# A Mamba-2 block with a feed-forward behind it: the head of the kernel worked by quarters of x, its loads reordered, and one half-projection moved ahead

## The diff under test

The head goes by quarters of x (two chunks of 128 tokens) instead of halves: squares, mean, root, norm and transposes each have a quarter as their unit. The loads are issued in another order, and the norm weights have a semaphore of their own. The first half of tile 0 is projected right after the first half of h, before the second half of x is transposed; it and the step projection wait for h tile by tile of the contraction. The step projection comes behind it. The copies into `h_own` move behind all high parts. The products that keep the clock up are 10 at the start and 5 between the first two quarters, where they were 18 and 7.

```diff
-IDLE_START, IDLE_HALF, IDLE_NORM, IDLE_TURN = 18, 7, 18, 4
+IDLE_START, IDLE_PAIR, IDLE_NORM, IDLE_TURN = 10, 5, 18, 4
...
         @block.sync
-            for i in range(4):
+            def load_x(i):
                 sp.dma_start(xs[:, 2 * i:2 * i + 2, :], x_v[:, 2 * i:2 * i + 2, :]).then_inc(x_loaded[i], 16)
-            sp.dma_start(norm_w_cols, norm_w).then_inc(small_loaded, 16)
-            sp.dma_start(dt_bias_col, dt_bias).then_inc(small_loaded, 16)
-            sp.dma_start(a_row[:, :], a_log.partition_broadcast(P)).then_inc(small_loaded, 16)
-            sp.dma_start(d_row[:, :], d_heads.partition_broadcast(P)).then_inc(small_loaded, 16)
-            sp.dma_start(dtw_raw, in_w[DT_ROW, :, :]).then_inc(dtw_loaded, 16)
...
+            load_x(0)
+            load_x(1)
+            sp.dma_start(norm_w_cols, norm_w).then_inc(norm_loaded, 16)
+            load_x(2)
             load_tile(0)
+            load_x(3)
+            sp.dma_start(dtw_raw, in_w[DT_ROW, :, :]).then_inc(dtw_loaded, 16)
+            load_tile(1)
+            sp.dma_start(dt_bias_col, dt_bias).then_inc(small_loaded, 16)
+            sp.dma_start(a_row[:, :], a_log.partition_broadcast(P)).then_inc(small_loaded, 16)
+            sp.dma_start(d_row[:, :], d_heads.partition_broadcast(P)).then_inc(small_loaded, 16)
             sp.dma_start(par[:, :, :], params).then_inc(par_loaded, 16)
             sp.dma_start(valid_cols, valid.partition_broadcast(P)).then_inc(valid_loaded, 16)
-            load_tile(1)
             load_tile(2)
...
         @block.gpsimd
-            for hf in range(2):
-                part = slice(4 * hf, 4 * hf + 4)
-                pool.wait_ge(xms_ready, hf + 1)
+            def root_x(i):
+                part = slice(2 * i, 2 * i + 2)
+                pool.wait_ge(xms_ready, i + 1)
                 nc.gpsimd.tensor_tensor(rstd_x[:, part], sum_sq[:, part], minus_halves[:, part], ALU.pow).then_inc(xrstd_ready, 1)
-            pool.wait_ge(dtw_hi, 1)
-            nc.gpsimd.tensor_tensor(flat(w_lo[:, dtw_slot, :, :]), dtw_raw, flat(w_hi[:, dtw_slot, :, :]).bitcast(F32),
-                                    ALU.subtract).then_inc(dtw_lo, 1)
...
+            for i in range(3):
+                root_x(i)
             split_lo(0)
+            root_x(3)
+            pool.wait_ge(dtw_hi, 1)
+            nc.gpsimd.tensor_tensor(flat(w_lo[:, dtw_slot, :, :]), dtw_raw, flat(w_hi[:, dtw_slot, :, :]).bitcast(F32),
+                                    ALU.subtract).then_inc(dtw_lo, 1)
             split_lo(1)
             split_lo(2)
...
         @block.scalar
-            act.wait_ge(small_loaded, 64)
+            for i in range(3):
+                squares(i)
+            split_hi(0)
+            act.wait_ge(norm_loaded, 16)
+            for j in range(K_TILES):
+                norm_hi(j)
+            squares(3)
             act.wait_ge(dtw_loaded, 16)
             nc.scalar.activation(flat(w_hi[:, dtw_slot, :, :]), dtw_raw, ACT.Copy).then_inc(dtw_hi, 1)
-            split_hi(0)
-            for j in range(2 * K_TILES):
-                hf, t = j // K_TILES, j % K_TILES
-                if j == K_TILES:
-                    split_hi(1)
-                act.wait_ge(xT_done, j + 1)
-                if hf:
-                    nc.scalar.activation(h_own[:, t, :], x_bank[j % 4][:, HALF - C_COLS:], ACT.Copy,
-                                         scale=norm_w_cols[:, t:t + 1]).then_inc(own_ready, 1)
-                nc.scalar.activation(h_hi[:, t, hf * HALF:(hf + 1) * HALF], x_bank[j % 4][:, :], ACT.Copy,
-                                     scale=norm_w_cols[:, t:t + 1]).then_inc(hhi_ready, 1)
+            for j in range(K_TILES, 2 * K_TILES):
+                norm_hi(j)
+            split_hi(1)
+            for t in range(K_TILES):
+                act.wait_ge(hlo_ready, K_TILES + t + 1)
+                nc.scalar.activation(h_own[:, t, :], x_bank[t][:, HALF - C_COLS:], ACT.Copy,
+                                     scale=norm_w_cols[:, t:t + 1]).then_inc(own_ready, 1)
+            act.wait_ge(small_loaded, 48)
...
         @block.vector
+            for i in range(2):
+                mean_squares(i)
+                norm_tokens(i)
+            mean_squares(2)
+            for j in range(K_TILES):
+                norm_lo(j)
+            mean_squares(3)
+            norm_tokens(2)
+            dve.wait_ge(x_loaded[3], 16)
+            nc.vector.tensor_scalar(acc[:, :], xs[:, PRE, :], 2.0, None, ALU.mult).then_inc(acc_started, 1)
+            dve.wait_ge(acc_started, 1)
+            norm_tokens(3)
+            for j in range(K_TILES, 2 * K_TILES):
+                norm_lo(j)
...
         @block.tensor
-            def three_passes(out_ap, lhs, rhs, n_k):
+            def three_passes(out_ap, lhs, rhs, n_k, arrived=None):
                 products = [(a, b, i) for i in range(n_k) for a, b in ((0, 0), (0, 1), (1, 0))]
                 for j, (a, b, i) in enumerate(products):
+                    if arrived is not None and not a:
+                        pe.wait_ge(hlo_ready if b else hhi_ready, arrived + i + 1)
                     ins = nc.tensor.matmul(out_ap, lhs[a](i), rhs[b](i), start=j == 0, stop=j == len(products) - 1)
...
+            def turn_x(i):
+                for t in range(K_TILES):
+                    for c in (2 * i, 2 * i + 1):
+                        if t == 0:
+                            pe.wait_ge(xn_ready, c + 1)
+                        if i == 2 and c == 4:
+                            pe.wait_ge(hlo_ready, t + 1)
+                        ins = nc.tensor.transpose(x_bank[t][:, c % 4 * P:c % 4 * P + P], xs[:, c, t * P:t * P + P], ident[:, :])
+                    if i % 2:
+                        ins.then_inc(xT_done, 1)
...
+            turn_x(0)
+            keep_clock(IDLE_PAIR)
+            turn_x(1)
+            project(0, 0)
+            turn_x(2)
+            turn_x(3)
+            pe.wait_ge(dtw_lo, 1)
+            project_dt(0)
+            project_dt(1)
             for k in range(N_TILES):
-                project(k, 0)
+                if k:
+                    project(k, 0)
```

More of the change, by code:

```diff
@@ L243, in build @@
         x_loaded = [sem(f"x_loaded{i}") for i in range(4)]
+        norm_loaded = sem("norm_loaded")
         small_loaded = sem("small_loaded")
@@ L606, in _, with squares @@
         def _(act):
[L608 to L613, removed]
-            act.wait_ge(small_loaded, 64)
+            def squares(i):
+                act.wait_ge(x_loaded[i], 16)
+                for c in (2 * i, 2 * i + 1):
+                    nc.scalar.activation(u_t[:, c % 2 * 512:c % 2 * 512 + 512], xs[:, c, :], ACT.Square,
+                                         accum_out=sum_sq[:, c:c + 1]).then_inc(xsq_ready, 1)
+                    if c:
+                        act.wait_ge(xsq_ready, c)
             def split_hi(n):
@@ L624, in split_hi, with norm_hi @@
                   .then_inc(whi_ready, 1)
+            def norm_hi(j):
+                hf, t = j // K_TILES, j % K_TILES
+                act.wait_ge(xT_done, j + 1)
+                nc.scalar.activation(h_hi[:, t, hf * HALF:(hf + 1) * HALF], x_bank[j % 4][:, :], ACT.Copy,
+                                     scale=norm_w_cols[:, t:t + 1]).then_inc(hhi_ready, 1)
+            for i in range(3):
[5 more added lines that the diff above has]
+            squares(3)
             act.wait_ge(dtw_loaded, 16)
             nc.scalar.activation(flat(w_hi[:, dtw_slot, :, :]), dtw_raw, ACT.Copy).then_inc(dtw_hi, 1)
-            split_hi(0)
-            for j in range(2 * K_TILES):
-                hf, t = j // K_TILES, j % K_TILES
-                if j == K_TILES:
-                    split_hi(1)
-                act.wait_ge(xT_done, j + 1)
-                if hf:
-                    nc.scalar.activation(h_own[:, t, :], x_bank[j % 4][:, HALF - C_COLS:], ACT.Copy,
-                                         scale=norm_w_cols[:, t:t + 1]).then_inc(own_ready, 1)
-                nc.scalar.activation(h_hi[:, t, hf * HALF:(hf + 1) * HALF], x_bank[j % 4][:, :], ACT.Copy,
-                                     scale=norm_w_cols[:, t:t + 1]).then_inc(hhi_ready, 1)
+            for j in range(K_TILES, 2 * K_TILES):
[6 more added lines that the diff above has]
+            act.wait_ge(small_loaded, 48)
             nc.scalar.activation(a_row[:, :], a_row[:, :], ACT.Exp).then_inc(sp_act, 1)
@@ L857, in _, with mean_squares, norm_tokens, norm_lo @@
         def _(dve):
-            def mean_squares(hf):
-                dve.wait_ge(xsq_ready, 4 * hf + 4)
-                part = sum_sq[:, 4 * hf:4 * hf + 4]
+            def mean_squares(i):
+                dve.wait_ge(xsq_ready, 2 * i + 2)
+                part = sum_sq[:, 2 * i:2 * i + 2]
                 nc.vector.tensor_scalar(part, part, 1.0 / D_MODEL, EPS, ALU.mult, ALU.add).then_inc(xms_ready, 1)
-            def norm_tokens(hf):
-                dve.wait_ge(xrstd_ready, hf + 1)
-                for c in range(4 * hf, 4 * hf + 4):
```

(18 more changed lines are left out.)

## What the kernel has to compute

```python
h = x * rsqrt(mean(x * x) + EPS) * norm_w              # 1024 tokens, 512 wide
proj = h @ in_proj_w.T                                 # gate, hidden, B, C, dt
gate, hBC, dt = split(proj)
hid, B, C = split(silu(causal_conv(hBC, conv_w, conv_b)))   # 4 taps
dt = softplus(dt + dt_bias)                            # 128 heads
A = -exp(A_log)
# scan over chunks of 128 tokens: Y_diag within the chunk, Y_off from the states before it
y = (Y_diag + Y_off) + Dp * hid
yg = y * silu(gate)
y = yg * rsqrt(mean(yg * yg, by group) + EPS) * gnorm_w
x = layernorm(x + (x + y @ out_proj_w.T))
x = layernorm(x + ffn(x))                              # gated, int weights with scales
```

## Where the time went without the edit

| | |
|---|---|
| time, median of 3 runs | 784.39 us (783.82 to 786.02) |
| the profiled execution's own time | 782.89 us |
| its span, slowest core | 781.2 us (all cores 778.0 to 781.2) |
| TensorE busy | 749.7 us, 96% |
| VectorE busy | 515.3 us, 66% |
| ScalarE busy | 501.8 us, 64% |
| GpSimd busy | 447.2 us, 57% |
| TensorE busy from 0 to 7.4 us / 7.4 to 21.6 us / 21.6 to 40 us | 5.88 / 8.02 / 18.23 us |
| granted clock in these three stretches | 1.00 / 0.88 / 1.00 |
| granted clock, mean of a core | 0.988 to 0.994 |

### Its profile

How to read it: one execution, slowest core, us unless ns; L and a number is a source line. 1 busy time by engine, 2 the same in 40 slices (tenths; PEclk the granted TensorE clock), 3 DMA queues, 4 the chain that set the end, 5 groups by cost and what they waited for, 6 DMA issues and landing times. The chain is left out here.

```text
span 781.2 us, 12112 instructions; the slowest of 8 cores (778.0 to 781.2 us)
## 1 busy us (share of the span) xinstructions
PE 749.7 (96%) x4374; PEld 645.2 (83%) x4374; DVE 515.3 (66%) x763; ACT 501.8 (64%) x807; POOL 447.2 (57%) x323
## 2 busy tenths in 40 slices
PE   6999999999999999999999999999999999996896
PEld 5778888888888888888888888888888888886784
DVE  2688666567665876677756866677756776578533
ACT  4857667584948567585839576666748585757440
POOL 3233866576655775675736765585747756478300
PEclk9999999999999999999999999999999999999999
DMA  7421053535362245335253326225353525115920
GB/s 199 130 94 45 27 109 101 103 82 119 81 125 68 63 74 134 69 81 123 81 122 81 75 62 146 62 64 122 82 121 83 105 61 132 41 31 133 333 99 13
DMA packets 36571, 75.69 MB, mean 97 GB/s; under 512 B 4512, under 2 KB 5024, under 8 KB 36512
## 3 DMA queue, kind: packets, MB, share of 16 engines
q1 hardware_dynamic: 36512, 74.92, 39.5%
HBM read 74.57 MB, written 0.33 MB: 96 GB/s over the span
## 5 line engine op out<-in xcount | busy, mean ns | idle before, releaser
L900 DVE SCALAR_TENSOR_TENSOR conv<-proj,par,conv 128x1023 f32<-128x1023 f32 (+2 forms) x216 | 276.6, 1281 | 109.7 <-ACT conv L672 104.6
L1148 PE MATMUL proj<-h_hi,w_hi 128*128 128x512 f32 x584 | 235.1, 403 | 1.1 <-DVE conv L900 0.9
L507 POOL TENSOR_TENSOR w_lo<-w_raw,w_hi 128x512 fp32r<-128x512 f32 x72 | 94.2, 1308 | 241.2 <-ACT w_hi L623 241.2
L1148 PE MATMUL proj<-h_hi,w_lo 128*128 128x512 f32 x584 | 230.9, 395 | 0.0
L1148 PE MATMUL proj<-h_lo,w_hi 128*128 128x512 f32 x584 | 230.6, 395 | 0.0
L672 ACT ACTIVATE conv<-proj,par 128x1024 f32<-128x1024 f32 x72 | 86.7, 1204 | 117.4 <-PE proj L1148 117.4
L528 POOL TENSOR_TENSOR hs_lo<-hs_f,hs_hi 128x896 fp32r<-128x896 f32 x63 | 135.7, 2153 | 5.1 <-ACT hs_hi L706 5.0
L1148 PEld LDWEIGHTS proj<-h_hi,w_lo 128*128 128x128 f32 x584 | 109.6, 188 | 26.4
L1148 PEld LDWEIGHTS proj<-h_hi,w_hi 128*128 128x128 f32 x584 | 109.7, 188 | 24.4 <-issue 1.7
L1148 PEld LDWEIGHTS proj<-h_lo,w_hi 128*128 128x128 f32 x584 | 109.9, 188 | 22.1
L678 ACT ACTIVATE conv<-conv 128x1024 f32<-128x1024 f32 x72 | 76.3, 1059 | 68.8 <-DVE conv L900 68.6
(11 more groups left out here) (166 smaller groups left out, 1162.3 us busy)
## 6 DMA issues: line engine op xcount, KB each, us to landing
w_raw<-in_w SPq DMA_DIRECT2D x72, 256.0 KB, 5.4
g_raw<-in_w SPq DMA_DIRECT2D x64, 256.0 KB, 4.3
wo_raw<-out_w SPq DMA_DIRECT2D x60, 256.0 KB, 3.5
f_raw<-w_ffn SPq DMA_DIRECT2D x11, 768.0 KB, 11.8
decay<-cs_rows SPq DMA_DIRECT2D x16, 512.0 KB, 8.3
xs<-x SPq DMA_DIRECT2D x4, 512.0 KB, 6.7
w_c<-in_w SPq DMA_DIRECT2D x8, 256.0 KB, 5.4
w_raw<-out_w SPq DMA_DIRECT2D x4, 256.0 KB, 7.2
```

The costliest lines, as they stand in the source:

```text
L507: nc.gpsimd.tensor_tensor(flat(w_lo[:, n % SPLIT_SLOTS, :, :]), w_raw[:, n % RAW_SLOTS, :], flat(w_hi[:, n % SPLIT_SLOTS, :, :]).bitcast(F ...
L900: nc.vector.scalar_tensor_tensor(dst[:, back:], src[:, 0:TOKENS - back], tap_col(g, ct, TAPS - 1 - back), dst[:, back:], ALU.mult, ALU.add)\
L1148: ins = nc.tensor.matmul(out_ap, lhs[a](i), rhs[b](i), start=j == 0, stop=j == len(products) - 1)
```

## A guess before measuring

TensorE, busy 96% of the span, was taken to bound the kernel. Of its 5.4 us gain only VectorE's taps' 3.1 us (33.62 - 30.5) would count: 784.4 - 3.1 = 781.3 us, range 779.0 to 783.3.

## Timing with the edit

New time over old: 0.9959, so close to no change.

The changed kernel takes 781.06 us (median of 5 runs, 780.81 to 781.94) against 784.39 us before: a ratio of 0.9959, 95% interval 0.9941 to 0.9976. That is 3.3 us, or 0.4%. The prediction was 781.3 us.

A forecast was written before the change was run, and what follows sets the result against it.

The forecast's parts named there:

- the first tap: Tile 0's first tap on ScalarE, after the step's logarithms: forecast near 30.5 us instead of 33.62 us, a 3.1 us gain.
- the first high part: Start of h's high parts in the head: forecast near 11.5 us, against 17.7 us before.
- The chain behind the step: ScalarE's exp, logarithms and first tap, then VectorE's taps: forecast to pass 3.1 us of TensorE's 5.4 us.
- the second half's norms: Second half of x: squares, root, norm and split one after another, last low part near 22 us; norms not sized separately.
- The last low part: End of the second half of x's path through squares, root, norm and split: forecast near 22 us.
- the last exp: The step's last exp on ScalarE, 3.6 us before the logarithms end: forecast near 26.9 us instead of 29.35 us.
- The idle stretch of TensorE: In the head, about 13.6 to 16.5 us: the first tile's first half was to fill this TensorE idle time.
- TensorE's clock: Slower case: half clock at the projections makes two halves of 12 products cost 5.6 us more, 786.9 us; slower 0.06.

## Looking back

### Why the prediction was right, and what its sum left out

The prediction was 781.3 us with a range of 779.0 to 783.3; the kernel took 781.06 us against 784.39 us before (ratio 0.9959, 0.9941 to 0.9976). The direction, the size and the place where the gain is limited were right. Two effects that decide whether the gain appears at all were not in the sum. That the time came within 0.3 us of the forecast is partly luck: the interval allows any gain from 1.9 to 4.6 us, the step that the sum counts, the first tap, gained 2.5 us where 3.1 us were forecast, and the mean span of the profiled executions fell by 1.8 us.

**The main cause.** The head ends 2.5 us earlier: the first tap of tile 0 starts at 30.81 us instead of 33.31 us in the mean of the eight cores, and what stands behind it follows (the first sums over tokens at 47.31 instead of 49.86 us). The cause is the order of the loads: the weights of tile 0 and of the step no longer make ScalarE wait, and the first high part of h starts at 12.5 instead of 16.3 us (at 14.7 us with the new order of loads alone, the rest by the quarters). This becomes a gain only where GpSimd's splits of the weights are kept off VectorE's norms and TensorE keeps its full clock. The new order of loads put alone into the old kernel made it slower, 785.9 us (ratio 1.0019). With one wait more, which holds the splits back until x is normed, it took 781.7 us (0.9968, 0.9957 to 0.9980), with the first tap at 31.55 us. So 1.8 of the 2.5 us need neither the quarters nor the moved half; the changed kernel's head is another 0.7 us shorter, and the times do not tell the two kernels apart, as their intervals overlap. The new quarters and the moved half with the old order of loads were slower than before, 787.2 us (1.0033). Loads and quarters without the moved half gave 784.5 us (0.9993), since the clock fell. All three together gave 781.1 us.

**The chain behind the step: right.** It was said that TensorE would win 5.4 us, and that ScalarE's chain (step, exp, logarithm, first tap) and VectorE's taps behind it would let only 3.1 us of them through. In the mean of the eight cores TensorE ended tile 0 4.55 us earlier and tile 1's taps started 2.55 us earlier. ScalarE's wait for TensorE ahead of the first tap (0.65 us) was gone on every core, and TensorE's wait for the taps grew from 0.3 to 1.5 us. The first tap gained 2.5 us. So the limit was named rightly and the gain was put 0.6 us too high: 0.3 us because the sum started from one core's 33.62 us, where the mean is 33.31 us, and 0.3 us because the first tap came at 30.8 us in the mean and not at 30.5 us (31.9 us on the worst core).

**The terms that were mis-sized: the first high part and the second half's norms.** The start of the high parts was put at 11.5 us and came at 12.5 us in the mean (11.55 us on the best cores, 13.54 us on the worst). The two norms of the last quarter took 1.66 us, where two norms beside no split take 0.88 us, on every core, for they meet GpSimd's split of the step weights. The last low part, forecast near 22 us, came at 23.1 us. The later steps were forecast with some room, so that the last exp was only 0.4 us late (27.3 instead of 26.9 us) and the first tap 0.3 us: errors that cancel in part.

**The idle stretch of TensorE: misread.** The prediction put the first tile's first half into a stretch from 13.6 to 16.5 us in which TensorE idled before. In the kernel before, on the core that was read, it transposed x until 14.96 us and ran warming products until 16.7 us; it stood still from there to 19.3 us:

```profile
13.05 1.91 PE L1169 MATMUL misc<-ident,xs 128*128 128x128 f32 x8
14.76 1.94 PE L1154 MATMUL proj<-ones 128*128 128x128 f32 x14
...
19.34 1.22 PE L1169 MATMUL turn<-ident,xs 128*128 128x128 f32 x8 [2.64 <-DVE h_lo L881]
```

The forecast for the half itself held all the same: its first product starts at 13.5 us in the mean, because the new head brings h and the weights by then.

**VectorE's norms and GpSimd's splits: not in the sum.** With the loads alone in the new order the weights are there before x is normed, three splits (1.28 to 1.45 us each) fall on four norms, and the four take 4.62 us instead of 1.67 us. Holding GpSimd back with one wait brought 1.67 us again, the first tap from 35.5 to 31.55 us and the time from 785.9 to 781.7 us (ratios 1.0019 and 0.9968, whose intervals are far apart). That is 3.9 us at the first tap from this collision, with the low clock behind it. The changed kernel avoids most of it by program order: GpSimd splits tile 0 after the third root, while VectorE waits for the first high part, and the step weights after the fourth. The kernel before has the collision on four of its eight cores, whose four norms take 2.69 to 3.73 us, and there the first tap comes 17.1 to 19.3 us after the first high part, where it comes after 15.9 us on the other four. The wait was not run with the old order of loads, so what it would give alone is open.

What the Trainium skill says in "SBUF — State Buffer", section "Who interferes with whom", fits this: VectorE in a two-port mode, which `tensor_scalar` can enter, and GpSimd share one pair of ports, and whichever starts first holds it for the whole instruction. The trace agrees: with the loads alone in the new order three norms of one core take 1.41 to 1.49 us each where one takes 0.48 us alone, and each ends 0.28 us after a split has ended (splits at 16.93, 18.34 and 19.74 us, norms at 17.21, 18.62 and 20.02 us). The low parts, which read one operand from PSUM, stay at 0.74 us beside the splits.

**TensorE's clock: named as the risk, seen from the wrong side.** The prediction's way to a slower kernel was that the clock would be half when the projections came, 786.9 us. In the changed kernel the granted clock was 1.00 from 16 to 24 us on all cores (1.00 is 2.4 GHz, 0.50 is 1.2 GHz). But the risk was real: with the moved half taken out again, TensorE was busy 0.74 of the 4 us from 12 to 16 us on one core and was granted 0.50 after it, and the step's second evacuation came at 27.6 instead of 25.9 us in the mean. Twelve warming products in that place brought the clock to 1.00, the evacuation to 26.0 us and the time from 784.5 to 782.5 us (ratios to the kernel before 0.9993 and 0.9977, whose intervals overlap). So by the traces the moved half gives twice. Counted from the first high part, the first tap comes after 20.4 us with the place empty, after 19.1 us with the warming products and after 18.4 us with the moved half: 1.3 us as work that keeps the clock, and 0.7 us as work that is done early. The sum held only the second. The Trainium skill, "TensorE: Matmul & The Clock Gate", section "What's actually happening", calls the throttled state the default, which activity releases; these stretches agree with it: the granted clock was 0.50 behind the empty place and 1.00 behind the filled one.

**What is open.** In the profiled executions the mean span fell by 1.8 us only, where the first sums were 2.55 us earlier and the time of the slowest core fell by 3.3 us. Between 726 and 740 us seven of the eight cores show a clock of 0.88 after the change, and three of the eight show 0.88 or 0.97 before; the one core with 1.00 after the change needs 729.4 us from the first sums to the end, the others 730.8 to 731.1 us. So up to 1.6 us seem to be taken by the clock near the end. Whether an earlier head leads to this more often, or it is chance of one execution, was not tried: in the other kernels of this study it fell on two to seven cores. Which core has its x late (first squares at 4.3 to 6.7 us before, 4.5 to 6.3 us after) changes from run to run as well.

### What to carry to other kernels

Loads that land earlier start other engines earlier, so ask what those will run beside: here the splits of GpSimd met the norms of VectorE and turned a gain into a loss, and one wait that orders them gave 781.7 us on the old structure, a ratio of 0.9968 where the whole rewrite gave 0.9959, which the times do not tell apart. Where the head has a hole on TensorE, put real work of the main stream into it; it counts twice, once as work done and once as clock kept for what follows. Compare heads by the mean over the cores of one late landmark, here the first tap, since the page shows a single core and its x may be 2 us late. Count it from an early landmark as well: in the changed kernel the first tap comes 18.35 to 18.37 us after the first high part on all eight cores, and in the kernel before after 15.9 to 19.3 us, and such a spread points at a collision.

### What the runs showed of the hardware

- Four norms of 128x512 float32 on VectorE, SBUF to SBUF with a scalar per partition, took 1.67 us alone and 4.62 us over three float32 subtractions of GpSimd from SBUF, on each of eight cores. The low parts (0.74 us each, one operand from PSUM) were not slowed.
- With no work between the transposes of the two halves of x, TensorE was busy 0.74 of 4 us on one core and was granted 0.50 behind it (over the whole of the next 4 us on five of the eight cores of that run), and the first two to four products of 512 columns in the step projection took 0.63 to 0.78 us instead of 0.39 us on seven of them.
- With the small loads and broadcasts ahead of it tile 0 kept ScalarE waiting 5.26 us until 16.8 us; issued between the third and the fourth quarter of x it was there when ScalarE came to it at 12.1 us, on the same core.
